# Holding back part of GpSimd's work until four low halves of the hidden values are made

### Which function is being tuned?

```python
x = x + xattn(layernorm(x), ctx, ctx)          # softmax attention over 512 keys
res1 = x; n = layer_norm(x, g1, be1)
x = res1 + n + (n @ mix_w + mix_b)
res = x; n = layer_norm(x, g2, be2)
flat = n.reshape(-1, 128)
probs = softmax(flat @ router_w)
combine = top-2 of probs, zero elsewhere       # [512, 8]
h = silu(einsum('td,edf->tef', flat, w1) + b1)
y = einsum('tef,efd->ted', h, w2) + b2
out = res + einsum('te,ted->td', combine, y)
```

### Which lines change?

GpSimd now waits for four low halves of the hidden values (`hidl_ready` at 4) before it subtracts for the fourth expert's `w1l`, the third's `w2l`, the four residual sums and the fourth's `w2l`. The second `w2l` and the third `w1l` stay ahead of the wait. The third `w2l` is now ahead of the residual sums. VectorE's four `last_b2` steps come with chunks 15 to 18 and no longer with 13 to 16.

```diff
-    LAST_B2_AT = 13
+    LAST_B2_AT = 15
     WEIGH_LAG = 10
+    FIRST_ALONE = 4
...
             pool.wait_ge(u2_dve, T - 1)
             first_low(2)
             second_low(1)
+            pool.wait_ge(hidl_ready, FIRST_ALONE)
             first_low(3)
+            second_low(2)
             for i in range(T):
                 residual(i)
-            second_low(2)
             second_low(3)
```

### What does the profiler show before the change?

One profiled execution on the slowest core, in us unless ns is written; L12 is line 12 of the kernel. 1 busy time (PEld: TensorE's weight loads), 2 busy tenths in 40 slices (PEclk: granted clock), 3 DMA queues, 4 the chain that ended last, 5 costly groups with the idle time before them and its releaser, 6 DMA issues.

```text
span 79.2 us, 1262 instructions
## 1 busy us (share of the span) xinstructions
PE 71.5 (90%) x349; PEld 54.2 (68%) x350; DVE 68.0 (86%) x203; ACT 52.8 (67%) x114; POOL 35.3 (45%) x35
## 2 busy tenths in 40 slices
PE   4999999998924999968999999999999999999960
PEld 1333647996602799717888888888888888889950
DVE  2899889589999967699999999999999999973570
ACT  6107879656304999938997969989669979980000
POOL 5007256620000499980590870029935918077000
PEclk9999999999999858999999999999999999999999
DMA  0686879999900000005984000000000000000004
GB/s 2 161 248 171 186 216 343 351 330 333 282 24 0 0 4 0 0 8 143 326 297 162 0 4 8 0 0 0 0 0 0 0 0 0 0 0 8 0 6 126
DMA packets 9234, 7.40 MB, mean 93 GB/s; under 512 B 696, under 2 KB 7308, under 8 KB 9228
## 3 DMA queue, kind: packets, MB, share of 16 engines
q1 hardware_dynamic: 9228, 7.32, 30.6%
HBM read 7.04 MB, written 0.28 MB: 93 GB/s over the span
## 4 chain that ended last, share of the span: by engine, by line
PE 82%; DVE 13%; issue 1%; DVEq 0%
PE bank L968 18%; PE bank L972 18%; PE bank L969 17%; PE bank L833 8%; PE bank L837 7%; PE bank L1024 5%; PE bank L875 4%; PE bank L898 3%; DVE hidl L773 2%; PE bank L961 2%; DVE hidh L767 1%; DVE stats L632 1%; DVE x L569 1%; DVE x L627 1%; DVE zb L618 1%
## 5 line engine op out<-in xcount | busy, mean ns | idle before, releaser
L773 DVE TENSOR_TENSOR hidl<-probs,hidh 128x512 fp32r<-128x512 f32 x28 | 27.7, 1031 | 0.1
L413 ACT ACTIVATE probs<-bank,const_cols 128x512 f32<-128x512 f32 x32 | 21.7, 690 | 5.3 <-DVE hidl L773 5.1
L265 POOL TENSOR_TENSOR w1l<-w1s,w1h 128x512 fp32r<-128x512 f32 x8 | 11.3, 1416 | 18.1 <-DVE qn L636 9.9
L420 ACT CAST hidh<-probs 128x512 fp32r<-128x512 f32 x26 | 16.1, 617 | 0.7 <-PE bank L972 0.7
L968 PE MATMUL bank<-n2h,w1h 128*128 128x512 f32 (+1 forms) x36 | 14.2, 394 | 0.0
L303 POOL TENSOR_TENSOR pT<-pT 128x512 f32<-128x512 f32 x5 | 8.6, 1718 | 12.5 <-DVE pT L784 12.4
L969 PE MATMUL bank<-n2h,w1l 128*128 128x512 f32 (+1 forms) x36 | 13.8, 384 | 0.0
L972 PE MATMUL bank<-n2l,w1h 128*128 128x512 f32 (+1 forms) x36 | 13.8, 382 | 0.0
L972 PE MATMUL bank<-hidl,w2h 128*128 128x512 f32 x28 | 11.0, 393 | 0.9 <-DVE hidl L773 0.9
L968 PE MATMUL bank<-hidh,w2h 128*128 128x512 f32 x28 | 11.1, 397 | 0.1
L969 PE MATMUL bank<-hidh,w2l 128*128 128x512 f32 x28 | 11.0, 393 | 0.0
(11 more groups left out here) (121 smaller groups left out, 111.7 us busy)
## 6 DMA issues: line engine op xcount, KB each, us to landing
w1s<-in_L_ffn_w_dram SPq DMA_DIRECT2D x8, 256.0 KB, 6.1
w2s<-in_L_ffn_w_dram SPq DMA_DIRECT2D x8, 256.0 KB, 6.1
weight_all<-weight_rows SPq DMA_DIRECT2D x7, 256.0 KB, 4.9
kv<-in_ctx_dram SPq DMA_DIRECT2D x2, 256.0 KB, 3.4
xs<-in_x_dram SPq DMA_DIRECT2D x2, 128.0 KB, 2.2
out_dram<-result SPq DMA_DIRECT2D x2, 128.0 KB, 1.8
mixw<-in_L_ffn_mix_w_dram SPq DMA_DIRECT2D x1, 64.0 KB, 1.8
mixb<-in_L_ffn_mix_b_dram SPq DMA_DIRECT2D x1, 64.0 KB, 3.4
```

Of the source, the lines that this page charges most:

```text
L265: nc.gpsimd.tensor_tensor(w1l[:, e], w1s[:, e], w1h[:, e].bitcast(F32), ALU.subtract).then_inc(w1l_ready, 1)
L413: nc.scalar.activation(hid[:, n % H_BUFS], chunk_ps(n)[:], ACT.Silu, bias=const_cols[:, n:n + 1]).then_inc(hid_ready, 1)
L420: nc.scalar.copy(hidh[:, n % H_BUFS], hid[:, n % H_BUFS]).then_inc(hidh_ready, 1)
L773: nc.vector.tensor_tensor(hidl[:, n % H_BUFS], hid[:, n % H_BUFS], hidh[:, n % H_BUFS].bitcast(F32), ALU.subtract).then_inc(hidl_ready, 1)
```

### What were the times without the change?

| | before |
|---|---|
| median time | 81.07 us (80.95 to 81.21, 3 runs) |
| profiled execution's own time | 80.94 us |
| its span, first to last instruction | 79.2 us |
| mean granted TensorE clock | 0.978 |
| PE (TensorE) busy | 71.5 us (90%) |
| DVE (VectorE) busy | 68.0 us (86%) |
| ACT (ScalarE) busy | 52.8 us (67%) |
| POOL (GpSimd) busy | 35.3 us (45%) |
| chain that ended last | PE 82%, DVE 13% |

### What did the forecast say?

TensorE was taken to bound the expert stage, VectorE its start. The early gain of at most 1.4 us would be spent in waiting, and about 1.5 us more, giving 82.6 us; range 80.0 to 83.6 us.

### Did it help?

New time over old: 1.0173, so slower.

| | before | changed |
|---|---|---|
| median time | 81.06 us (80.95 to 81.21, 4 runs) | 83.19 us (82.18 to 84.07, 4 runs) |
| ratio | | 1.0173, 95% interval 1.0104 to 1.0242 |
| profiled execution's time, span | 80.94 us, 79.2 us | 82.77 us, 80.9 us |
| mean granted TensorE clock of it | 0.978 | 0.979 |
| DVE busy, POOL busy | 68.0 us, 35.3 us | 69.0 us, 38.7 us |

The kernel became 1.7% slower, about 1.4 us. The ratio compares fast executions alone: two of the changed kernel's four, at a mean clock of 0.96, count as slow and are left out, and with them the plain median is 2.1 us higher. The two profiles have almost the same mean clock and can be laid over each other.

What follows compares the result with a forecast made beforehand.

Steps and rivals of the forecast that it cites:

- The early gain: Start of the projections: the first one's third pass could start at about 34.46 instead of 35.90 us, at most 1.4 us gained.
- VectorE loses 1.8 us less at the start, 3.8 to 4.8 us more later: Behind chunk 3: two GpSimd meetings removed (1.8 us), w1l, two w2l and residual sums added; VectorE 2 to 3 us later.
- A slack of 0.25 us at chunk 20: Chunk 20's low half ends about 63.5 us, wanted at 63.74 us; 2.0 us of delay makes its third pass 1.75 us later.
- The weight halves stay early enough, and the bias steps hardly count: Expert stage: weight halves stay early enough; the moved bias steps hardly count, still ending before chunk 20; no size given.
- The other side: Behind chunk 3: GpSimd's moved work fits at little cost, nearly the whole early gain stays, about 79.9 us; faster 0.27.

### Why was the prediction right?

The prediction was 82.6 us, slower with a chance of 0.65; the ratio gives 82.5 us and the plain median is 83.2 us. The direction and the main mechanism came true. Two steps of its working did not, and their errors nearly cancelled, so that the number is so close is partly luck.

**The main cause.** VectorE had no idle time between the first and the last low half of the expert stage, and GpSimd's 128x512 subtractions cost it 1.10 us each when they run beside its casts and low halves. The change took two such meetings away at the start, where they held TensorE up, and put w1l, two w2l and the residual sums where VectorE was already saturated: it went through chunks 4 to 11 in 14.94 instead of 11.25 us, and TensorE waited for its low halves. The kernel before with two more 128x512 subtractions, read by nothing, and no other edit took 1.018 times as long; the changed kernel took 1.017 times. The wait itself is harmless: with the wait kept but the two late w2l cut to 8 columns, and w1l and the residual sums made before it, VectorE needed 11.24 us for that stretch and TensorE 36.03 us from the first projection's third pass to the last's (36.13 us before), and executions at a mean clock of 1.00 were 2.2% faster than before.

**The early gain, at most 1.4 us, by clearing GpSimd from beside the first two VectorE steps.** Right: the third pass of the first projection started at 34.49 instead of 35.90 us.

**VectorE loses 1.8 us less at the start, 3.8 to 4.8 us more later, 2 to 3 us net, from there on.** Nearly right up to chunk 11. From the first cast to the w1 cast behind chunk 3 it was 1.70 us shorter (3.32 against 5.02 us); chunks 4 to 11 took 3.69 us more, just under the estimate. Net it was 2.00 us late behind chunk 11 (51.28 against 49.28 us), the lower end, from which the sum was made. The oversized term is the residual sums: 3.5 us long, they cost VectorE 1.07 us with w1l ahead and 0.42 us beside it (14.49 against 13.42 us, 14.94 against 14.52 us). The delay did not stay at 2 us: the low half of chunk 17 ended 1.48 us late, that of chunk 20 0.90 us.

**A slack of 0.25 us at chunk 20 makes its third pass 1.75 us late.** Wrong. The slack was misread from the kernel before. Its four low halves from 60.05 us on are those of chunks 19 to 22, and the two that met GpSimd are chunks 20 and 21. A window that ends at 62 us holds the first two:

```profile
60.05 2.38 DVE L773 TENSOR_TENSOR hidl<-probs,hidh 128x512 fp32r<-128x512 f32 x2
```

So chunk 20's low half ended at 62.43 and not at 63.5 us, 1.31 us ahead of its third pass at 63.74 us. The smallest lead behind the first two chunks was 0.72 us, at chunk 17 (58.86 against 59.58 us). TensorE was held earlier: at chunks 8 to 11, where its head start of 1.46 us turned into 0.15 us of delay, and at chunks 16 and 17 (0.82 us late). Chunk 20's third pass came 0.92 us late, not 1.75 us, and its low half was 1.33 us ahead of it. In the sum 1.75 us had become 1.5 us without a reason.

**The weight halves stay early enough, and the bias steps hardly count.** The first half is wrong, and it is where the rest of the delay comes from. VectorE made the four low halves of chunks 19 to 22 in 3.59 us, where it had needed 4.69 us: GpSimd's addition was the one held up this time. Its row in GpSimd's timeline of the kernel before:

```profile
60.21 1.68 POOL L303 TENSOR_TENSOR pT<-pT 128x512 f32<-128x512 f32 x1 [2.09 <-DVE pT L784]
```

and of the changed kernel, with the last expert's w1l behind it:

```profile
61.95 3.15 POOL L307 TENSOR_TENSOR pT<-pT 128x512 f32<-128x512 f32 x1 [2.35 <-DVE pT L788]
65.06 1.75 POOL L266 TENSOR_TENSOR w1l<-w1s,w1h 128x512 fp32r<-128x512 f32 x1
```

That w1l ended at 66.80 us (63.59 us before), and TensorE began the first hidden chunk of the last expert at 66.95 us after 0.51 us idle; the projections behind it went from 0.92 to 1.68 us late. The profile names a SiLU that ended at 66.81 us, but in the program this hidden chunk waits for the SiLU four chunks back, which ended at 64.61 us, and for this w1l. In the three other kernels with the same wait TensorE began 0.15 us behind the end of that w1l each time. The held addition hangs on the bias steps: with them put back alone it took 1.67 us, the four low halves 4.69 us again, and there was no such wait. But then TensorE waited longer for the low halves of chunks 16 and 17 (26.43 us from the first third pass to chunk 17's, against 25.91 us), and the projections took 38.99 instead of 39.29 us, so the bias steps are about 0.3 us. That the last third pass was late by just the forecast 1.75 us, of which 0.92 us through VectorE's low halves and 0.76 us through GpSimd's w1l, is luck.

**The other side: VectorE's load fits in at little cost and the early gain is kept, 79.9 us.** It did not come true for this change, and the kernel with both late w2l cut to 8 columns shows what it needs: VectorE went through chunks 4 to 11 in 11.24 us, as in the kernel before (11.25 us), and in the executions at a mean clock of 1.00 the gain was kept.

**Not in the prediction: what the start had hidden.** In the kernel before, TensorE waited for VectorE at 35.90 us, and the span hardly depended on its clock ahead of that: 79.1 to 80.0 us at a mean clock of 0.96 (two more there took 80.5 and 80.9 us), 79.2 to 79.5 at 0.98 and 79.1 to 79.5 at 1.00. With that wait gone a stretch at 1.2 GHz ahead of it counts. The first third pass started at 34.49 us in the changed kernel at 0.98 and at 35.47 us with its bias steps back at 0.96; with the start as before, but two subtractions added later, it came at 36.15 us at 0.96, only 0.25 us later than 35.90 us at 0.98. The spans follow. The changed kernel's were 80.4 and 80.9 us at 0.98, and 81.8 and 82.3 us at 0.96. With w1l and the residual sums ahead of the wait they were 79.3 to 79.9 us and 80.2 to 80.7 us. With the two late w2l cut to 8 columns they were 77.5 us at 1.00, and 79.1 and 79.7 us at 0.96, where none of the gain is left. So the 1.7% holds for executions with the short slow stretch; with the long one the changed kernel loses more. Why one execution has the longer stretch and another none is left open, and so is whether the order of GpSimd's work has a part in it.

### What carries over to other kernels?

Before moving GpSimd's work away from one VectorE step, look at what VectorE does where it will land: with no idle time there, each 128x512 subtraction beside its casts and low halves cost 1.1 us of VectorE, and only VectorE's lead over TensorE (here 0.72 us at its least behind the first chunks, less whatever TensorE gains at the start) can pay for it. Read that lead from single instructions; the end of one in a group of four can't be guessed. The residual sums and w1l cost VectorE little beside the short routing steps, where the kernel before had them: two such steps took 0.31 and 0.34 us there and 0.14 and 0.19 us in the changed kernel. Look at both sides of a meeting: GpSimd's work is held up as well, and here TensorE waited for a w1l at the end. When a wait is removed, ask also what it covered, such as a slow clock ahead of it.

### What did the runs show of the hardware?

- VectorE's two-input subtraction and its cast, both with all operands in SBUF, took 0.69 and 0.41 us alone and up to 1.78 and 1.52 us beside a GpSimd subtraction of 1.4 to 1.75 us. In the longest blocked stretches one VectorE instruction ended for each GpSimd instruction (three low halves in 5.18 us beside subtractions of 1.73 and 1.74 us), so the two alternate rather than share. The Trainium skill, "SBUF — State Buffer", section "SBUF: two separate sides", says that the port pair which the two share "is an **exclusive lock**, not a bandwidth split", held for a whole instruction. The traces agree: a low half of 1.65 us that started at 34.20 us ended 0.55 us after GpSimd's subtractions, at 35.30 us.
- VectorE's weighing, which reads one operand from PSUM and one from SBUF, took 0.74 us beside a GpSimd subtraction (49.59 us of the changed kernel) and 0.74 us without one (59.39 us of the kernel before). The same section counts among the holders of the lock only VectorE instructions with two SBUF inputs or in a mode that uses both ports; this row agrees.
- The blocking goes both ways: four residual sums took 1.74 us beside VectorE's small routing steps (in the kernel before) and 3.52 us beside its low halves (in the changed kernel), and GpSimd's 128x512 addition 1.68 and 3.15 us.
